# The scan stage of a one-core kernel: small operations spread out, two sums moved to TensorE, the loop unrolled

## What was changed

- VectorE's small dependent operations (norms, router) become generators. `Between` starts one behind a step and takes it one link further after each half product.
- The weighted sum of the two convolutions moves from ScalarE and VectorE to TensorE (`mix`, with scaled identities), and the last two sums of the step size move from VectorE to TensorE (`sizes`). ScalarE copies the results out of PSUM.
- GpSimd's product waits for the second half product of the next state and not for the first. Its indirect stores move from steps 0 to 7 to steps 8 to 15.
- The gate's half z goes from PSUM through Silu at once. Several pieces move to other steps; the router's last piece moves to the sequence after.
- The hardware loop is gone; all 16 sequences are written out.

```diff
+class Between:
+
+    def __init__(self):
+        self.parts = []
+
+    def begin(self, part):
+
+        if next(part, self) is not self:
+            self.parts.append(part)
+
+    def step(self):
+        for part in list(self.parts):
+            if next(part, self) is self:
+                self.parts.remove(part)
+
+    def finish(self):
+        while self.parts:
...
-                nc.vector.tensor_scalar(k.gates[:, :], k.gates[:, :], gmax[:, :], None, ALU.mult)
+                chain(nc.vector.tensor_scalar(k.gates[:, :], k.gates[:, :], gmax[:, :], None, ALU.mult))
+                for c in range(2):
+                    nc.vector.tensor_scalar(k.mixer[:, c, :], k.ident[:, :], k.gates[:, c:c + 1], None, ALU.mult)
...
+            def mix(s):
+
+                pe.wait_ge(silu_done, s + 1)
+                pe.wait_ge(z_done, s * DT + DT)
+                for dt, out in enumerate((psA, psR)):
+                    if dt == 1:
+                        pe.wait_ge(G.taken, min(s + 2, BATCH))
+                        at_least(pe, added, s - 1)
+                        at_least(pe, R.rowed, s - 2)
+                    nc.tensor.matmul(out[:, :], mixer[:, 0, :], pre[:, dt, :], start=True, stop=False)
+                    nc.tensor.matmul(out[:, :], mixer[:, 1, :], pre[:, DT + dt, :], start=False, stop=True).then_inc(mixes, 1)
...
+            def sizes(s):
+
+                pe.wait_ge(turned, min(s + 2, BATCH))
+                pe.wait_ge(v_ready, s + 1)
+                for dt, out in enumerate((psA, psR)):
+                    if dt == 1:
+                        at_least(pe, R.centred, s - 1)
+                    nc.tensor.matmul(out[:, :], k.ident[:, :], v[:, dt, :], start=True, stop=False)
+                    if dt == 0:
+                        pe.wait_ge(rest_ready, s + 1)
+                    nc.tensor.matmul(out[:, :], k.ident[:, :], rest[:, dt, :], start=False, stop=False)
+                    if dt == 0:
+                        pe.wait_ge(l_ready, s + 1)
+                    nc.tensor.matmul(out[:, :], k.ident[:, :], absv[:, dt, :], start=False, stop=True).then_inc(sized, 1)
...
+            for s in range(BATCH):
+                b = s % 2
+                before, after, later, older = there(s - 1), there(s + 1), there(s + 2), there(s - 2)
+                for n in range(NB):
+                    if n == 0 and before:
+                        total(s - 1, 1 - b, NB - 2)
+                        total(s - 1, 1 - b, NB - 1)
+                    if n >= 2:
+                        total(s, b, n - 2)
+                    if n == 0 and later:
+                        gather(s + 2)
+                    if n == 2 and before:
+                        out(s - 1)
+                    if 1 <= n <= 4 and after:
+                        conv(s + 1, n - 1, psA[:, :])
+                    if n == 5 and older:
+                        places(s - 2)
+                    if n in (5, 6) and after:
+                        conv_z(s + 1, n - 5, psA[:, :])
+                    if n == 8 and after:
+                        mix(s + 1)
+                    if n == 9 and after:
+                        project(s + 1, 1 - b)
+                    if n == 10 and before:
+                        logits(s - 1)
+                    if n == 10 and after:
+                        steps(s + 1, 0)
+                    if n == 11 and after:
+                        steps(s + 1, 1)
+                    if n == 12 and before:
+                        R.pe_1b(nc, pe, s - 1, 1 - b)
+                    if n == 12 and later:
+                        flip(s + 2)
+                    if n == 14 and after:
+                        sizes(s + 1)
+            total(LAST, 1, NB - 2)
+            total(LAST, 1, NB - 1)
+            places(LAST - 1)
+            pe.wait_ge(R.rowed, LAST)
...
+                at_least(act, y_ready, s - 1)
+                nc.scalar.activation(zs[:, b, 0, :], front[0], ACT.Silu).then_inc(z_done, 1)
+                act.wait_ge(emptied, s * 4 + 4)
                 nc.scalar.activation(pre[:, :, :], pre[:, :, :], ACT.Silu).then_inc(silu_done, 1)
-                nc.scalar.activation(zs[:, b, :, :], zs[:, b, :, :], ACT.Silu).then_inc(z_done, 1)
+                act.wait_ge(z_fronted, s * DT + 2)
+                nc.scalar.activation(zs[:, b, 1, :], front[1], ACT.Silu).then_inc(z_done, 1)
                 act.preload_act_table_set("natural_log_exp_and_others")
-                act.wait_ge(silu_done, s + 1)
-                nc.scalar.activation(xc[:, b, :, :], pre[:, 0:DT, :], ACT.Identity, scale=gates[:, 0:1]).then_inc(halved, 1)
+
+            def to_xc(s, b):
+                for dt, front in enumerate((psA, psR)):
+                    act.wait_ge(mixes, s * DT + dt + 1)
+                    nc.scalar.activation(xc[:, b, dt, :], front[:, :], ACT.Copy).then_inc(mixed, 1)
...
+            def to_delta(s, b):
+                for dt, front in enumerate((psA, psR)):
+                    act.wait_ge(sized, s * DT + dt + 1)
+                    nc.scalar.activation(delta[:, b, dt, :], front[:, :], ACT.Copy).then_inc(delta_ready, 1)
...
+            for s in range(BATCH):
+                b = s % 2
+                before, after, later = there(s - 1), there(s + 1), there(s + 2)
+                for n in range(NB):
+                    if n + 2 < NB:
+                        decay(s, b, n + 2)
+                    elif after:
+                        if n + 2 == NB:
+                            to_delta(s + 1, 1 - b)
+                        decay(s + 1, 1 - b, n + 2 - NB)
+                    if 2 <= n <= 5 and after:
+                        empty(s + 1, n - 2, psA[:, :])
+                    if n == 5 and later:
+                        N.act_root(nc, act, s + 2)
+                    if n == 6 and before:
+                        R.norm.act_root(nc, act, s - 1)
+                    if n == 6 and after:
+                        silu(s + 1, 1 - b, (psA[:, :], psA[:, :]))
+                    if n == 8 and after:
+                        to_xc(s + 1, 1 - b)
+                    if n == 9 and after:
+                        to_low(s + 1)
+                    if n == 9 and before:
+                        R.act_0(nc, act, s - 1, 1 - b, (s - 1) // 2)
+                    if n == 10 and before:
+                        R.act_1(nc, act, s - 1, 1 - b)
+                    if n == 10 and later:
+                        normal(s + 2)
+                    if n == 11 and after:
+                        soften(s + 1)
+                    if n == 13 and before:
+                        R.act_2(nc, act, s - 1)
+                    if n == 13 and later:
+                        to_hT(s + 2)
...
-                if n + 1 < NB or there(s, 1):
-                    pool.wait_ge(dBx_half, s * NB + n + 2)
...
+            for s in range(BATCH):
+                for n in range(NB):
+                    pool.wait_ge(h_ready, s * NB + n + 1)
+                    if s < LAST or n + 1 < NB:
+                        pool.wait_ge(dBx_done, s * NB + n + 2)
+                    at_least(pool, y_summed, s * NB + n - RP + 1)
+                    nc.gpsimd.tensor_tensor(HC[:, n % RP, :, :], H[:, n % RH, :, :], BC[:, n // CHUNK % SLOTS, 1, n % CHUNK:n % CHUNK + 1, :].to_broadcast([P, DT, SEQ]), ALU.mult).then_inc(hc_ready, 1)
+                    if n >= 8 and there(s - 2):
+                        R.pool_one(pool, s - 2, s % 2, n - 8)
...
-            def mix(s, b):
-                dve.wait_ge(halved, s + 1)
-                nc.vector.scalar_tensor_tensor(out=xc[:, b, :, :], in0=pre[:, 2:4, :], scalar=gates[:, 1:2], in1=xc[:, b, :, :],
-                                               op0=ALU.mult, op1=ALU.add).then_inc(mixed, 1)
...
-            def step_sizes_1(s, b):
+            def correct(s):
 
                 dve.wait_ge(one_ready, s + 1)
-                chain(nc.vector.scalar_tensor_tensor(out=rest[:, :, :], in0=rest[:, :, :], scalar=-1.0, in1=soft, op0=ALU.add, op1=ALU.subtract))
-
-            def step_sizes_2(s, b):
-                dve.wait_ge(l_ready, s + 1)
-                chain(nc.vector.tensor_tensor(rest[:, :, :], absv, rest[:, :, :], ALU.subtract))
-                nc.vector.tensor_tensor(delta[:, b, :, :], rest[:, :, :], v[:, :, :], ALU.add).then_inc(delta_ready, 1)
-                dve.wait_ge(delta_ready, s + 1)
-                if positive(s):
-                    dve.wait_ge(dBx_done, s * NB)
+                nc.vector.scalar_tensor_tensor(out=rest[:, :, :], in0=rest[:, :, :], scalar=-1.0, in1=soft, op0=ALU.add, op1=ALU.subtract, reverse1=True).then_inc(rest_ready, 1)
+
+            def weigh(s, b):
+                dve.wait_ge(delta_ready, s * DT + DT)
+                at_least(dve, dBx_done, s * NB)
                 nc.vector.tensor_tensor(ux[:, :, :], delta[:, b, :, :], xc[:, b, :, :], ALU.mult).then_inc(ux_ready, 1)
...
-                if positive(s * NB + n):
-                    dve.wait_ge(h_half, s * NB + n)
```

(159 more changed lines are left out.)

126 lines of the change are left out of this document (41 added, 85 removed).

## The computation

```python
xz = jnp.einsum('bld,ed->bel', hidden_states, W_in)
x, z = (xz[:, :d_inner], xz[:, d_inner:])
x1 = _dwconv_silu(x, conv_w1, conv_b1, 1)
x2 = _dwconv_silu(x, conv_w2, conv_b2, 2)
gate = jax.nn.softmax(conv_gates)
xc = gate[0] * x1 + gate[1] * x2
x_dbl = jnp.einsum('bld,ed->ble', jnp.swapaxes(xc, 1, 2), W_x)   # dt_low, B, C
delta = jax.nn.softplus(jnp.einsum('blr,dr->bld', dt_low, W_dt) + b_dt)
def step(h, inp):
    dlt_t, B_t, C_t, x_t = inp
    h = h * jnp.exp(dlt_t[:, :, None] * A) + dlt_t[:, :, None] * B_t[:, None, :] * x_t[:, :, None]
    return (h, jnp.einsum('bdn,bn->bd', h, C_t))
y = (ys + D_param * xT) * jax.nn.silu(jnp.swapaxes(z, 1, 2))
return jnp.einsum('bld,od->blo', y, W_out)
```

## The kernel as it stood

| | |
|---|---|
| median of 3 runs | 3384.87 us (3381.82 to 3385.06) |
| the profiled execution's own time, its span | 3378.88 us, 3377.1 us |
| TensorE matmul (PE) busy in the span | 2491.7 us (74%) |
| VectorE (DVE) busy | 2167.0 us (64%) |
| GpSimd (POOL) busy | 1671.1 us (49%) |
| ScalarE (ACT) busy | 1585.4 us (47%) |
| 1800 to 2800 us, in the scan: PE, DVE, ACT, POOL busy | 803.74, 958.13, 604.63, 588.90 us |
| granted TensorE clock in that stretch | 0.90 |

### One profiled run, no edit

One profiled execution on the slowest core, in us unless ns is written; L12 is line 12 of the kernel. 1 busy time (PEld: TensorE's weight loads), 2 busy tenths in 40 slices (PEclk: granted clock), 3 DMA queues, 4 the chain that ended last, 5 costly groups with the idle time before them and its releaser, 6 DMA issues. The chain is left out here.

```text
span 3377.1 us, 51040 instructions
## 1 busy us (share of the span) xinstructions
PE 2491.7 (74%) x12640; PEld 1765.7 (52%) x12640; DVE 2167.0 (64%) x6388; ACT 1585.4 (47%) x3126; POOL 1671.1 (49%) x1350
## 2 busy tenths in 40 slices
PE   3229996777399955279976877888878778749992
PEld 3229985555399833279952333333333333229992
DVE  4234446666444443435536999999999999964553
ACT  3115554444255533145535566555666565525551
POOL 4645541333355435645522565666655556644551
PEclk9999998777599976589987898989899988979996
DMA  9137771111277732167732343333434333327776
GB/s 304 45 103 221 217 216 52 47 50 32 75 223 220 217 96 78 58 195 220 220 110 107 122 136 119 128 119 128 137 122 139 126 122 125 122 74 228 222 220 179
DMA packets 268802, 478.97 MB, mean 142 GB/s; under 512 B 37453, under 2 KB 181803, under 8 KB 268560
## 3 DMA queue, kind: packets, MB, share of 16 engines
q1 hardware_dynamic: 225280, 405.41, 40.0%
q0 software_dynamic: 34816, 68.00, 5.6%
q10 hardware_dynamic: 8592, 4.33, 0.4%
HBM read 383.22 MB, written 98.54 MB: 143 GB/s over the span
## 5 line engine op out<-in xcount | busy, mean ns | idle before, releaser
L1496 POOL TENSOR_TENSOR ssm_HC<-ssm_H,ssm_BC 128x1024 f32<-128x1024 f32 x256 | 602.8, 2355 | 521.5 <-DVE ssm_psX L1558 479.1
L1321 PE MATMUL ssm_psY<-ssm_HC,ident 128*128 128x512 f32 x1024 | 540.0, 656 | 165.8 <-POOL ssm_HC L1496 164.2
L1321 PEld LDWEIGHTS ssm_psY<-ssm_HC,ident 128*128 128x128 f32 x1024 | 197.0, 204 | 437.6 <-POOL ssm_HC L1496 221.2
L1429 ACT ACTIVATE ssm_dA<-ssm_delta,A 128x511 f32<-128x511 f32 x512 | 332.3, 709 | 105.1 <-DVE ssm_delta L1533 89.0
L1566 DVE TENSOR_TENSOR_SCAN ssm_H<-ssm_dA,ssm_psX 128x512 f32<-128x512 f32 x256 | 309.9, 1211 | 5.8 <-issue 4.0
L1568 DVE TENSOR_TENSOR_SCAN ssm_H<-ssm_dA,ssm_psX 128x512 f32<-128x512 f32 x256 | 305.9, 1195 | 0.0
L397 POOL DMA_INDIRECT xslots<-att_r_xn,att_r_idx x128 | 126.7, 990 | 258.4 <-DVE att_r_idx L377 222.0
L1283 PE MATMUL ssm_psA<-ssm_hT,Wtap 128*128 128x512 f32 x512 | 232.9, 597 | 3.2 <-ACT ssm_pre L1390 2.3
L801 POOL DMA_INDIRECT a_back<-a_yr,a_to_row x144 | 140.1, 973 | 160.3 <-DVE a_yr L876 123.3
L801 POOL DMA_INDIRECT b_back<-b_yr,b_to_row x144 | 140.1, 973 | 160.2 <-DVE b_yr L876 121.0
L801 POOL DMA_INDIRECT c_back<-c_yr,c_to_row x144 | 140.1, 973 | 152.8 <-DVE c_yr L876 119.0
(11 more groups left out here) (516 smaller groups left out, 5910.3 us busy)
## 6 DMA issues: line engine op xcount, KB each, us to landing
ssm_BC<-bc_rows SPq DMA_DIRECT2D x128, 1024.0 KB
a_W<-in_l_pack SPq DMA_DIRECT2D x72, 514.0 KB
b_W<-in_l_pack SPq DMA_DIRECT2D x72, 514.0 KB
c_W<-in_l_pack SPq DMA_DIRECT2D x72, 514.0 KB
d_W<-in_l_pack SPq DMA_DIRECT2D x72, 514.0 KB
a_xs<-xslots SPq DMA_DIRECT2D x72, 131.0 KB
b_xs<-xslots SPq DMA_DIRECT2D x72, 131.0 KB
c_xs<-xslots SPq DMA_DIRECT2D x72, 131.0 KB
```

The lines of the kernel that those rows point to most:

```text
L1321: last = nc.tensor.matmul(psY[:, dt, :], k.ident[:, :], HC[:, n % RP, dt, :], start=(n == 0), stop=(n == NB - 1))
L1429: last = nc.scalar.activation(dA[:, n % RA, dt, 1:], delta[:, b, dt, 1:], ACT.Exp, scale=A[:, dt, n:n + 1])
L1496: nc.gpsimd.tensor_tensor(HC[:, n % RP, :, :], H[:, n % RH, :, :], BC[:, n // CHUNK % SLOTS, 1, n % CHUNK:n % CHUNK + 1, :].to_broadcast([ ...
```

## Measured

Slower: a run takes 1.3% more time than it did.

The changed kernel takes 3426.84 us (median of 7 runs, 3417.47 to 3434.01), the kernel before 3384.62 us beside it: a ratio of 1.0128, 95% interval 1.0111 to 1.0145. The change makes the kernel slower by 1.3%, 42 us.

A forecast was written before the change was run, and what follows sets the result against it. VectorE, busy 72.28 of 74.19 us a sequence, was taken to set the pace; gaining 5.3 us over 15 sequences gives 80 us, with the loop 89, less about 4 for the tail: 3300 us, range 3264 to 3345.

The forecast's parts named there:

- What VectorE loses: Scan stage: mix, two step-size sums (3.7 us) and cheaper small chains (3.6 us) leave VectorE, 7.3 us off 74.2 a sequence.
- The issue gap of the loop: In front of the first half product: writing out the loop removes 8.1 us in 700 us, about 9 us over five turns.
- What TensorE gets: Scan stage: ten added float32 matmuls a sequence, 9 us, making TensorE 68.7 us of 74.19 at granted clock 0.93.
- the slower case that the prediction named: TensorE becomes the bound, ten matmuls cost 18 us, period near 77 us, time near 3425 us; chance of slower 0.08.
- I take 2 us of new waits: Before the next sequence's decays: sums travel TensorE, ScalarE and back, router's exponential sits behind ScalarE's soften; 2 us a sequence.
- The later release of GpSimd's product is covered by the rings: Scan stage: GpSimd's product is released later, and the rings were claimed to cover that; no size given.

The follow-up runs named there:

- the reordered kernel: Changed kernel with all its work kept and only queue order changed (mix, projection, norms, logits, exponential, flipped-input copy, two VectorE requests): ratio 0.9895 to the kernel before.

## Afterwards

### Why the prediction was wrong

The forecast was 3300 us and 89% for faster; measured were 3426.84 us against 3384.62 us, slower by 1.3%.

- **Main cause.** The change put work for neighbouring sequences into the engines' in-order queues at places where its input is not there yet, or behind operations that wait for something else. Read from the traces, the waits form a loop: VectorE's next state releases GpSimd's product, TensorE's sum waits for that product, the mix, the projection and the step sizes stand behind that sum, and VectorE waits for a result that stands behind the step sizes. From the Silu to the projection the way went from 5.3 to 12.6 us, and VectorE, which had hardly waited, waited 12.1 us a sequence. That the order is the cause is shown by two runs: with mix, projection and the copies between them one or two steps earlier and nothing else altered, the ratio to the kernel before fell from 1.0128 to 0.9981; with the order changed in several more places and all added work kept, it was 0.9895.
- **What VectorE loses: right.** Forecast were 7.3 us a sequence off 74.2 us, idle time between small operations included and the loop's gap not; VectorE's busy time fell from 72.28 to 66.14 us, 6.1 us, and no idle time is left between the spread small operations. The issue gap of the loop is gone too. The prediction gave it 9 us; the whole trace of before has four such gaps, 8.1 us in all.
- **What TensorE gets: right, and harmless.** Forecast were 68.7 us a sequence, measured 68.47, at a granted clock that rose from 0.93 to 0.96. With 4 of the 10 added matmuls left out TensorE was busy 65.3 us, and the scan stayed within 2.6 us of 1221.4 us. So the slower case that the prediction named, TensorE as the bound with its added matmuls at double price, is not what happened; that the time it gave (3425 us) was met is chance.
- **The step that failed: "I take 2 us of new waits".** The prediction took 2 us a sequence off the gain for waits that the new order makes; measured are 12.1 us, and even in the best order tried 6 us were left. It named the longer way of the step-size sums and the router's exponential. In the changed kernel VectorE doesn't wait for the sums in a usual sequence and waits only 0.2 us for the exponential; those waits came up, with 4.6 and 5.1 us, when others were taken out. It waits 7.8 us for the router's logits and 2.6 us for a norm's square root, which the prediction doesn't name. The 2 us were a guess, and the waits of before couldn't give the number: VectorE, busy 72.3 us in a period of 74.2, hides any chain through the other engines that isn't longer than the period. What was missing was to add up that chain along the queues. How long it is in the kernel before wasn't measured. That it got longer is shown on one piece, the way from the Silu to the projection; that taking work off VectorE also uncovered it is a reading, which fits the reordered kernel: VectorE busy 66.1 us in a period of 72.3.
- **"The later release of GpSimd's product is covered by the rings": not so, but the release is a small part of it.** One product started at 2059.86 us though its scan ended at 2054.4, since it waits for VectorE's next state and VectorE stood still. TensorE's sums, and the mix behind them, came late by that. The first half product of that state, for which the kernel before waits, ended only 0.9 us ahead of the second, so most of the 5.4 us would have been waited by the old rule too. And the wait can't simply go: with it taken away the kernel took 1.0347 times the kernel before, as small VectorE operations were then held up. Release by the first half product was not tried in the new order.
- **The longest wait was not the place to mend.** With the router's logits alone put ahead of the step-size matmul, VectorE's wait for them fell from 7.8 to 0.5 us and came back as 2.0 us in front of the correction and 5.1 us in front of the router's maximum; the ratio rose to 1.0168. With two norm applications moved out of the way of the step sizes it fell to 1.0025.
- **Undoing the mix alone was no cure.** With the mix back on VectorE and ScalarE the ratio was 1.0268; the projection still came 12.7 us after the Silu, behind the same kind of sum. Why this kernel is slower than the changed one was not found.
- **What stays open.** That the waits close in a loop is read from the traces; the runs show only that the order makes them. The reordered kernel has a period of 72.3 us where VectorE and TensorE are each busy 66 us; the rest wasn't followed up, nor what each of its moves gives. How much the written-out loop and the spread small operations are worth alone wasn't measured.

### What to carry to other kernels

When an engine is busy nearly the whole period, ask how long the longest chain through the other engines is before taking work off it: the period can't fall below that chain, and a chain that ends just in time shows no wait. In a pipeline of in-order queues price each moved piece by what stands ahead of it, above all by operations that wait for an engine which in turn waits for this piece. If a wait that is taken away comes back further on, look for the loop and shorten the piece that all its parts pass, not the place where the wait is longest.

### What the runs showed of the hardware

Some small VectorE operations were held up while GpSimd's product ran, depending on where their inputs lie. In the run in which that product waits for its scan alone, L364 (two inputs in SBUF, 32 elements) took 1.28 us on average, in place of 0.18, and up to 2.41, and three such operations of four elements took 1.9 us in place of 0.15; a reduction with one input (L366, 172 ns) and the half products and scans, which have one of their two inputs in PSUM, kept their times. Groups of VectorE in that run:

```profile
L364 DVE TENSOR_TENSOR ssm_r_work<-ssm_r_prob,ssm_r_pv 128x32 f32<-128x32 f32 x26 | 33.4, 1283 | 0.0
L203 DVE SCALAR_TENSOR_TENSOR ssm_r_var<-ssm_r_var,ssm_r_odd 128x4 f32<-128x4 f32 x13 | 25.3, 1945 | 0.0
...
L366 DVE TENSOR_REDUCE ssm_r_top<-ssm_r_work 128x4 f32<-128x32 f32 x25 | 4.3, 172 | 0.0
```

The Trainium skill, page "SBUF — State Buffer", section "Who interferes with whom", says that a VectorE instruction with two SBUF inputs contends with a GpSimd instruction that reads SBUF, and one with at most one SBUF input, outside its two-port modes, doesn't. These rows agree.

TensorE's clock fell behind some of the waits that the order made. In the changed kernel the four instructions that add one state's product took 3.41 us (from 2087.37 us, granted clock 0.56) behind a wait of 1.93 us and a single pair of matmuls, which still had 1.00. Elsewhere they took 1.88 us, and 1.98 us behind another wait of 1.87 us:

```profile
2095.90 1.98 PE L1357 MATMUL ssm_psY<-ssm_HC,ident 128*128 128x512 f32 x4 [1.87 <-POOL ssm_HC L1557]
```

So a wait in the chain can cost more than its own length, but doesn't always. With mix and projection earlier in the queue TensorE did the same work in 66.6 us a sequence at a granted clock of 0.98, in place of 68.5 us at 0.96.
